# Second attention: the row maxima of both heads put into the query image by one copy of the whole image

## The chip, the cores and the metric

The kernel runs on one core of a Trainium2 chip. It uses that core's five engines: TensorE (PE), VectorE (DVE), ScalarE (ACT), GpSimd (POOL) and SyncE (SP, which issues most DMAs). The metric is the device time of one execution in microseconds (us); less is better. The time before is 1266.02 us, the median of three runs (1265.98 to 1266.17).

## The reference

A small language-model tower over 2 sequences of 1024 tokens, 192 channels wide. Three convolutions over the one-hot tokens and a layer norm give h. Then come a first attention with 12 heads of 64, and a feed-forward block that has an attention of its own with 12 heads of 16. The change touches only that second attention. Cut to what matters:

```python
nl = _ln(x[:B2], n1l_g, n1l_b); ns = _ln(x[B2:], n1s_g, n1s_b)
a_large = _attn_branch(nl, w_qkv, w_proj, b_proj, H, C)
a_small = sum(gumbel_weights[i] * _attn_branch(ns, ..., H // ALPHA[i], C // ALPHA[i]) for i in range(3))
x = x + concatenate([a_large, a_small])          # then the MLP branches, in the same manner

def _attn_branch(...):                           # hd = 16, N = 1024 tokens, H = 12
    a = softmax(einsum('bhnd,bhmd->bhnm', q, k) * hd ** -0.5)
    o = einsum('bhnm,bhmd->bhnd', a, v)          # then masked heads, w_proj, b_proj
```

The softmax is taken with the row maximum subtracted, and the kernel keeps near-fp32 precision by splitting operands into a high and a low part of type fp32r.

## The kernel before

**Images.** For each of the 12 pairs of heads (6 pairs in each of 2 batches) a *query image* `q2p(n)` and a *key image* `k2p(n)` lie in SBUF, 128 rows x 1024 columns, fp32r. Each head of the pair has 64 rows: high part, low part, a block that begins at row 32 of the 64, and the high part again (in the key image the block's counterpart is rows of ones, so what stands in the query image's rows 32 and 33 is added to every score). Rows 32 and 33 are zero when the image is loaded and later receive minus the row maximum, as a high and a low part. The images rotate through three buffers.

**The work on a pair, in TensorE's program (L1463 to L1500).**
- `b2_job` (L1385, matmul L1394): scores with queries as rows, one head and half the keys at a time, into one of three PSUM banks. DVE reduces each bank to a maximum (`row_max2`, L1046), 32 reduces a pair. These run 22 half-steps (`AHEAD`) ahead of the softmax, so they belong to a later pair.
- `split_max2` (DVE, L1053 to L1059) turns the maxima of a pair into a high and a low bfloat16 part in `MZ`, a 128 x 128 tile per key block whose other columns are zero.
- `m2_job` (L1409, here "M"): eight matmuls of an `MZ` tile against a bfloat16 identity turn the maxima into rows, in PSUM rows 32, 33, 96 and 97.
- `rows_of_maximum` (ACT, L765): two copies of 2 rows x 1024 columns, one a head, write these rows into the query image.
- `c2_job` (L1418, matmul L1426): scores with keys as rows, maximum already subtracted; ACT takes the exponential (L791); `pv2` (L1431, L1440) multiplies with the values.

One pair has eight steps `s_`, each with four `b2_job`, four `c2_job` matmuls (two pieces for ACT) and one `pv2`. TensorE executes its program in the written order. M, the pieces of scores and the later scaling rows share a ring of two PSUM slots of two banks each (`slot(k)`, list `RING`); before a slot is written again `slot_free(k)` waits for the reader of the entry two places earlier. M for pair n+1 is placed at the start of the last step of pair n, so the second score piece of that step takes M's slot and waits for the copies:

```python
elif kind == "M":
    pe.wait_ge(m_written, 2 * (RING[k - 2][1] + 1))
```

M for pair 0 stands alone ahead of the first step (L1473).

**Where the identities are.** `identF` (fp32) and `identB` (bfloat16) are made at the start. `W2LC`, fp32r, 4 x 192 columns, holds weights of the first attention in all its columns early on, and weights of the second attention in columns 0 to 3 x 192 later. The `MZ` columns 0 and 1 are written in the first attention. DVE's order at the turn from the first to the second attention is in `before1` (L1008): the last reciprocal, the last scaling of outputs, then additions of the projection to `HT`.

Of the kernel before, what the change touches and what calls it, by code (L numbers as in the profile page):

```python
# [10 lines left out]
ACT = mybir.ActivationFunctionType  # L11
AX = mybir.AxisListType

P = 128
# [3 lines left out]
C = 192  # L18
# [3 lines left out]
HALF = S // 2  # L22
# [17 lines left out]
def tower(nc, a, out):  # L40
    with ExitStack() as ctx:
        def sb(name, shape, dt=F32):
            return ctx.enter_context(nc.sbuf_tensor(name, shape, dt))

        def sem(name):
            return ctx.enter_context(nc.semaphore(name))
# [18 lines left out]
        W2LC = sb("W2LC", [P, 4 * C], F32R)  # L65
        WP1 = sb("WP1", [P, 2, PAIRS, C])
        WP2 = sb("WP2", [MROW, B, 2, C])
        MZ = sb("MZ", [P, 2, KB, P], BF16)
# [2 lines left out]
        NM2 = sb("NM2", [P, 2, KB, 2])  # L71
        DRO = sb("DRO", [P, 3 * HALF])
        RQ = sb("RQ", [P, 2 * P])
        REC, ORAW = [DRO[:, i * HALF:(i + 1) * HALF] for i in range(2)]
        spread = sb("spread", [4 * H, 2 * 4, MROW])
        identF = sb("identF", [P, P])
# [36 lines left out]
        def q2p(n):  # L113

            return QK[:, (n % 3) * 2 * S:(n % 3) * 2 * S + S]

        def k2p(n):

            return QK[:, (n % 3) * 2 * S + S:(n % 3) * 2 * S + 2 * S]
# [8 lines left out]
        def slot(k):  # L128

            return PS[:, 4 + 2 * (k % 2):6 + 2 * (k % 2), :]  # L130
# [52 lines left out]
        def proj_bank(t):  # L183
            return PS[:, (0, 1, 4, 5, 6, 7, 0, 1, 4, 5, 6, 7, 0, 1, 2, 3)[t], 0:C]
# [72 lines left out]
        loaded2 = [sem(f"loaded2_{i}") for i in range(3)]  # L257
        b2_ready = sem("b2_ready")
        row2 = sem("row2")
        nm2_done = sem("nm2_done")  # L260
        mz2_hi = sem("mz2_hi")
        mz2_ready = sem("mz2_ready")
# [2 lines left out]
        m_written = sem("m_written")  # L265
# [82 lines left out]
        RING = []  # L348
# [12 lines left out]
        def exps_up_to(k):  # L361
            return sum(key[0] == "C" for key in RING[:k + 1])
# [7 lines left out]
        def _(sp):  # L370
# [31 lines left out]
            def spread_rec(u):  # L402
# [4 lines left out]
                for q in range(4):  # L407
                    for e in range(2):
                        at = D1 * (q // 2) + 32 * e
                        sp.dma_start(REC[at:at + 32, 2 * P * (q % 2):2 * P * (q % 2) + 2 * P], RQ[32 * q:32 * q + 32, :])\  # L410
                            .then_inc(rec_spread, 16)
# [212 lines left out]
        def _(act):  # L624
# [94 lines left out]
            for u in range(NU):  # L719
                for i in range(KB):  # L720
                    if i == KB - 1 and u + 1 < NU:
                        max_rows(u + 1)
                    k, g = RING1_NO["C", u, i], KB * u + i
# [41 lines left out]
            def rows_of_maximum(n):  # L765

                k = RING_NO["M", n]
                act.wait_ge(ring_ready, k + 1)
                for e in range(2):
                    at = 64 * e + 32  # L770
                    nc.scalar.activation(q2p(n)[at:at + 2, :].rearrange("p (x n) -> p x n", x=2), slot(k)[at:at + 2, :, :],  # L771
                                         ACT.Copy).then_inc(m_written, 1)

            def copy_o2(n):
                act.wait_ge(pv2_done, KB * (n + 1))
# [3 lines left out]
                nc.scalar.activation(O2S[n % 2], PS[:, 3, :], ACT.Copy).then_inc(o2_copied, 1)  # L779

            rows_of_maximum(0)
            for s_ in range(STEPS):
                n, i = s_ // KB, s_ % KB
                if i == KB - 1 and n < NPAIR - 1:
                    rows_of_maximum(n + 1)
                for hh in range(2):
                    k = RING_NO["C", s_, hh]
                    act.wait_ge(ring_ready, k + 1)
                    if hh == 0 and s_ >= 3:
                        act.wait_ge(pv2_done, s_ - 2)  # L790
                    nc.scalar.activation(prob2(s_)[:, :, HALF * hh:HALF * hh + HALF], slot(k), ACT.Exp).then_inc(exp_done, 1)  # L791
                if i == 0 and n > 0:
                    copy_o2(n - 1)
# [15 lines left out]
        def _(dve):  # L809
# [154 lines left out]
            def recip(u):  # L964
                dve.wait_ge(aux_ready, AUX_NO["D", u] + 1)
                if u:
                    dve.wait_ge(rec_spread, 128 * u)
                nc.vector.reciprocal(RQ[:, :], AUX[:, 0:2 * P]).then_inc(rec_done, 1)  # L968

            def outputs(u):  # L970
                b, p, odd = UNITS[u]
                dve.wait_ge(o_copied, u + 1)
                dve.wait_ge(rec_spread, 128 * (u + 1))
                for lo in range(2):
                    half = lo if odd == 0 else 1 - lo
                    rows_ = slice(D1 * lo, D1 * lo + D1)
                    nc.vector.tensor_tensor(OT[rows_, b, p, half, :], ORAW[rows_, :], REC[rows_, :], ALU.mult)\
                        .then_inc(ot_done, 1)
# [29 lines left out]
            def before1(j, g):  # L1008
                if (j, g) == (3, 1):
                    recip(NU - 1)  # L1010
                    outputs(NU - 1)
                for t in range(4 * g, 4 * g + 4):
                    dve.wait_ge(proj_ready, t + 2)
                    note_used(nc.vector.tensor_tensor(HT[:, t, :], proj_bank(t), HT[:, t, :], ALU.add))
                dve.wait_ge(proj_used, used[0])
# [3 lines left out]
            def note_used(ins):  # L1019
                used[0] += 1  # L1020
                ins.then_inc(proj_used, 1)
            dve.wait_ge(ht_ready, 1)
            layer_norms(1, before1)
            def part_low(n):

# [106 lines left out]
        def _(pe):  # L1132
# [3 lines left out]
            for t in range(TB):  # L1136
                pe.matmul(PS[:, t // 2, 256 * (t % 2):256 * (t % 2) + C], QK[0:CONV_ROWS, P * t:P * t + P], WS,
                          start=True, stop=True).then_inc(conv_out, 1)
# [3 lines left out]
            for p in range(PAIRS):  # L1142
                mm = pe.matmul(PS[:, 7, 0:C], bvc[:, p:p + 1].broadcast_to([P, P]), WP1[:, 0, p, :],
                               start=(p == 0), stop=(p == PAIRS - 1))
# [182 lines left out]
            for t in range(TB):  # L1327
# [10 lines left out]
                for p in range(PAIRS):  # L1338
                    mm = pe.matmul(proj_bank(t), OT[:, b, p, half, P * blk:P * blk + P], WP1[:, half, p, :],  # L1339
                                   start=(p == 0), stop=(p == PAIRS - 1))  # L1340
# [56 lines left out]
            def slot_free(k):  # L1397

                if k < 2:
                    return  # L1400
                kind = RING[k - 2][0]
                if kind == "C":
                    pe.wait_ge(exp_done, exps_up_to(k - 2))
                elif kind == "M":
                    pe.wait_ge(m_written, 2 * (RING[k - 2][1] + 1))
                else:
                    pe.wait_ge(scaled, SCALE_NO[RING[k - 2][1:]] + 1)

            def m2_job(n):  # L1409
                k = RING_NO["M", n]  # L1410
                pe.wait_ge(mz2_ready, n + 1)
                slot_free(k)
                for i in range(KB):
                    mm = pe.matmul(slot(k)[:, i // 4, P * (i % 4):P * (i % 4) + P], MZ[:, n % 2, i, :], identB[:, :],
                                   start=True, stop=True)
                mm.then_inc(ring_ready, 1)

            def c2_job(s_, hh, e):  # L1418

                n, i, k = s_ // KB, s_ % KB, RING_NO["C", s_, hh]  # L1420
                if e == 1:
                    if i == 0 and hh == 0:
                        pe.wait_ge(m_written, 2 * (n + 1))
                    slot_free(k)
                at = slice(64 * e, 64 * e + 64)
                mm = pe.matmul(slot(k)[:, e, :], k2p(n)[at, P * i:P * i + P], q2p(n)[at, HALF * hh:HALF * hh + HALF],  # L1426
                               start=True, stop=True)
                if e == 0:
                    mm.then_inc(ring_ready, 1)
# [14 lines left out]
            def spread2(b, g):  # L1444

                k = RING_NO["S", b, g]
                pe.wait_ge(rec2_done, 1 if b == 0 else 2 + g)
                slot_free(k)
                for q in range(4):
                    mm = pe.matmul(slot(k)[0:MROW, q // 2, 256 * (q % 2):256 * (q % 2) + 256],  # L1450
                                   spread[:, 4 * g + q, :], R2T[b and 1 + g][:, :], start=True, stop=True)
                mm.then_inc(ring_ready, 1)
# [12 lines left out]
            for w in range(AHEAD):  # L1465
# [4 lines left out]
                elif w < 16:  # L1470
                    v2_tile(w)
            pe.wait_ge(q2_high, 16 + TB)
            m2_job(0)  # L1473
            for s_ in range(STEPS):
                n, i = s_ // KB, s_ % KB
                w = AHEAD + 2 * s_
                if i == KB - 1 and n < NPAIR - 1:
                    m2_job(n + 1)
                for hh in range(2):
                    for e in range(2):  # L1480
                        if w + hh < BJOBS:
                            b2_job(2 * (w + hh) + e)
                        c2_job(s_, hh, 1 - e)
                if s_ > 0:
                    pv2(s_ - 1)
                if s_ in SCALE_AT:
                    spread2(*SCALE_AT[s_])
                if n == NPAIR - 1:
                    if i == 0:
                        pe.wait_ge(row2, 2 * BJOBS)  # L1490
                        pe.wait_ge(scaled, 2)
                    if i < 6:
                        proj2(i)
# [36 lines left out]
            for g in range(4):  # L1530
# [10 lines left out]
                for tb in range(4):  # L1541
# [3 lines left out]
                    for e in evals:  # L1545
                        w = WF2[:, 0 if g < 2 else e + 1]
                        for m in range(FB):
                            mm = pe.matmul(PS[:, 4 + tb, 0:KEEP[e]], HB[:, e, m, P * tb:P * tb + P],  # L1548
                                           w[:, C * m:C * m + KEEP[e]], start=(e == 0 and m == 0),
                                           stop=(e == evals[-1] and m == FB - 1), skip_group_check=True)  # L1550
# [85 lines left out]
```

## Time and profile before

| | |
|---|---|
| median of three runs | 1266.02 us |
| the profiled execution | 1262.04 us, span 1260.0 us |
| mean granted TensorE clock | 0.962 of full speed |
| busy: PE / DVE / ACT / POOL | 1072.4 / 817.4 / 642.3 / 484.8 us |
| instructions | 14710 |

The second attention's steps run from about 823 to 1115 us of the span. "Busy" for TensorE is modelled from instruction records, so its share does not say that it runs at its peak. A wait is attributed to what released it last. In the rows below, a line of several instructions in a row is merged: "x8" are eight records, and the time is that of the whole line. A fp32 matmul leaves two records for one instruction; bfloat16 and fp32r matmuls leave one.

### The profile page before, as it was taken

To read this page: it belongs to the slowest core of one execution; us is meant where nothing else is said; L and a number is where in the kernel's file an instruction comes from. 1 tells how busy PE (TensorE), PEld (TensorE's weight loads), DVE (VectorE), ACT (ScalarE), POOL (GpSimd) and SP (SyncE) were. 2 spreads that over 40 slices of the span, in tenths; PEclk is the share of its full clock that TensorE was granted. 3 is DMA by queue.
4 is the path that set the end of the run, shared out by engine and by line. 5 is a ranking of instruction groups with operands and counts; after the bars stand their busy time and mean duration, and the time that the engine had idled before them with its cause. 6 is when DMAs were issued, how large, how long until landed. Compare 5 with 4: busy or idle time off the path is not lost.

```text
span 1260.0 us, 14710 instructions
## 1 busy us (share of the span) xinstructions
PE 1072.4 (85%) x5516; PEld 615.9 (49%) x5516; DVE 817.4 (65%) x1190; ACT 642.3 (51%) x781; POOL 484.8 (38%) x244
## 2 busy tenths in 40 slices
PE   2557999989999999989999966988888878866998
PEld 2446545545554545545554664532222323325888
DVE  4754687787687787787775253978888887525000
ACT  2344545544554455445544223277788776825233
POOL 3130767667667766666776226220000000004300
PEclk9889999999999999999999987989999999978999
DMA  5934111111211211111110007501111111000000
GB/s 137 124 88 146 34 42 42 51 50 29 64 26 51 58 36 48 53 33 52 51 29 23 15 23 245 181 34 42 40 62 51 40 39 39 10 24 0 26 13 14
DMA packets 45314, 68.11 MB, mean 54 GB/s; under 512 B 11238, under 2 KB 32041, under 8 KB 45017
## 3 DMA queue, kind: packets, MB, share of 16 engines
q1 hardware_dynamic: 32700, 60.89, 18.2%
q10 hardware_dynamic: 12544, 6.29, 1.7%
q8 instruction: 44, 0.72, 0.3%
q14 instruction: 26, 0.21, 0.1%
HBM read 26.15 MB, written 20.45 MB: 37 GB/s over the span
## 4 chain that ended last, share of the span: by engine, by line
PE 65%; DVE 22%; ACT 5%; issue 4%; SPq 2%; POOL 1%; DMA 1%; ACTq 0%; DVEq 0%; POOLq 0%
PE PS L1285 13%; PE PS L1236 7%; PE PS L1440 7%; DVE MC L1046 6%; DVE MC L955 6%; PE PS L1394 6%; PE PS L1270 5%; PE PS L1204 4%; PE PS L1271 4%; PE PS L1548 4%; PE PS L1511 3%; DVE RQ L968 3%; PE PS L1339 2%; DVE WL L936 2%; PE PS L1171 1%
## 5 line engine op out<-in xcount | busy, mean ns | idle before, releaser
L575 POOL TENSOR_TENSOR PA<-PA 128x1024 f32<-128x1024 f32 x140 | 332.4, 2374 | 100.8 <-ACT PA L728 91.4
L955 DVE TENSOR_REDUCE MC<-PS 128x1 f32<-128x1024 f32 x192 | 233.5, 1216 | 134.0 <-PE PS L1236 133.4
L728 ACT ACTIVATE PA<-PS 128x1024 f32<-128x1024 f32 x192 | 196.7, 1026 | 179.4 <-PE PS L1271 179.3
L1046 DVE TENSOR_REDUCE MC<-PS 128x1 f32<-128x512 f32 x384 | 239.2, 683 | 52.1 <-PE PS L1394 52.1
L791 ACT ACTIVATE PA<-PS 128x1024 f32<-128x1024 f32 x192 | 194.0, 1024 | 63.0 <-PE PS L1426 60.9
L1285 PE MATMUL PS<-PA,V 128*64 128x512 f32 x768 | 186.2, 605 | 0.4 <-ACT DRO L710 0.3
L1394 PE MATMUL PS<-QK 64*128 64x512 f32 x384 | 142.7, 464 | 39.3 <-DVE MC L1046 27.6
L1270 PE MATMUL PS<-QK 128*128 128x512 f32 x384 | 160.9, 419 | 0.2 <-ACT QK L703 0.2
L1236 PE MATMUL PS<-QK 128*128 128x512 f32 x384 | 127.8, 414 | 37.2 <-DVE MC L955 37.2
L1271 PE MATMUL PS<-QK 128*128 128x512 f32 x384 | 152.1, 396 | 0.0
L1426 PE MATMUL PS<-QK 64*128 64x512 f32 x384 | 134.6, 464 | 18.6 <-ACT QK L771 15.8
L538 POOL COPY BIG<-BIG 128x256 f32<-128x256 f32 x12 | 4.8, 402 | 358.9 <-ACT BIG L662 358.9
L1394 PEld LDWEIGHTS PS<-QK 64*128 64x128 f32 x384 | 65.3, 191 | 149.1 <-DVE MC L1046 116.7
L1440 PE MATMUL PS<-PA,BIG 128*17 128x512 f32 x768 | 105.5, 623 | 0.0
L1270 PEld LDWEIGHTS PS<-QK 128*128 128x128 f32 x384 | 72.3, 188 | 65.2 <-issue 47.0
L1236 PEld LDWEIGHTS PS<-QK 128*128 128x128 f32 x384 | 65.8, 188 | 76.8 <-DVE MC L955 43.3
L572 POOL TENSOR_TENSOR PA<-PA 128x1024 f32<-128x1024 f32 x24 | 57.4, 2391 | 94.3 <-ACT PA L728 94.3
L1285 PEld LDWEIGHTS PS<-PA,V 128*64 128x64 f32 x768 | 46.4, 136 | 90.4 <-issue 77.6
L1271 PEld LDWEIGHTS PS<-QK 128*128 128x128 f32 x384 | 72.6, 189 | 11.9
L946 DVE SCALAR_TENSOR_TENSOR QK<-PS,qkb,QK 64x512 fp32r<-64x512 f32 x96 | 72.1, 751 | 6.5 <-ACT QK L697 3.4
L697 ACT ACTIVATE QK<-PS,qkb 64x512 fp32r<-64x512 f32 x96 | 65.5, 682 | 20.8 <-PE PS L1204 16.9
L1426 PEld LDWEIGHTS PS<-QK 64*128 64x128 f32 x384 | 59.4, 190 | 31.6 <-ACT QK L771 21.0
(161 smaller groups left out, 1358.9 us busy)
## 6 DMA issues: line engine op xcount, KB each, us to landing
QK<-QK SPq DMA_DIRECT2D x48, 256.0 KB, 2.9
VD<-BIG ACTq DMA_DIRECT2D x16, 384.0 KB, 3.2
V<-VD SPq DMA_DIRECT2D x12, 512.0 KB, 3.9
DRO<-RQ SPq DMA_DIRECT2D x192, 32.0 KB, 1.8
QK<-QI SPq DMA_DIRECT2D x12, 512.0 KB, 3.7
QK<-KI SPq DMA_DIRECT2D x12, 512.0 KB, 4.6
KI<-PA SPq DMA_DIRECT2D x12, 384.0 KB, 5.1
QI<-QK SPq DMA_DIRECT2D x6, 384.0 KB, 4.0
```

The source lines that it names most:

```text
L575: nc.gpsimd.tensor_tensor(psum_of(u), prob(g), psum_of(u), ALU.add).then_inc(psum_step, 1)
L728: nc.scalar.activation(prob(g).rearrange("p (x n) -> p x n", x=2), slot(k), ACT.Exp, scale=D1 ** -0.5)\
L791: nc.scalar.activation(prob2(s_)[:, :, HALF * hh:HALF * hh + HALF], slot(k), ACT.Exp).then_inc(exp_done, 1)
L955: nc.vector.tensor_reduce(MC[:, u % 2, i:i + 1], B1, AX.XY, ALU.max, negate=True).then_inc(rowmax, 1)
L1046: nc.vector.tensor_reduce(MC2[:, n % 2, i, e, hh:hh + 1], PS[:, (2 * w + e) % 3, :], AX.X, ALU.max)\
L1236: mm = pe.matmul(B1[:, hh, :], q1_of(u)[:, P * i:P * i + P], k1_of(u)[:, HALF * hh:HALF * hh + HALF], start=True, stop=True)
L1270: pe.matmul(slot(k)[:, hh, :], k1_of(u)[:, P * i:P * i + P], q1_of(u)[:, cols], start=True, stop=False)
L1271: mm = pe.matmul(slot(k)[:, hh, :], k2_of(u)[:, P * i:P * i + P], q2_of(u)[:, cols], start=False, stop=True)
L1285: mm = pe.matmul(psO[D1 * lo:D1 * lo + D1, :], V1[:, g % 2, i, D1 * odd:D1 * odd + D1], prob(KB * u + i)[:, HALF * half:HALF * half + HALF ...
L1394: pe.matmul(PS[:, t % 3, :], q2p(n)[at, P * i:P * i + P], k2p(n)[at, HALF * hh:HALF * hh + HALF], start=True, stop=True).then_inc(b2_ready, 1)
L1426: mm = pe.matmul(slot(k)[:, e, :], k2p(n)[at, P * i:P * i + P], q2p(n)[at, HALF * hh:HALF * hh + HALF], start=True, stop=True)
L1440: mm = pe.matmul(PS[at:at + V2W, 3, :], V2[:, b, i, h + e, :], prob2(s_)[:, e, HALF * half:HALF * half + HALF], start=(i == 0), stop=(i == ...
```

## The change

For each pair, M first sends the query image itself through an identity into the two banks (two matmuls of 128 x 512 columns, one a bank, that begin the accumulation), and the eight `MZ` matmuls add to what they left. ACT then copies all 128 rows x 1024 columns back into the query image in one instruction, in place of two copies of two rows. `slot_free` moves ahead of the wait for the maxima. The semaphore `m_written` counts one a pair in place of two. The identity is fp32r and lies in the free last columns of `W2LC`; DVE writes it once, in `before1` at (3, 1), and there also clears columns 0 and 1 of `MZ`, since all rows are now added to.

```diff
+        identR = W2LC[:, 3 * C:3 * C + P]
...
-                for e in range(2):
-                    at = 64 * e + 32
-                    nc.scalar.activation(q2p(n)[at:at + 2, :].rearrange("p (x n) -> p x n", x=2), slot(k)[at:at + 2, :, :],
-                                         ACT.Copy).then_inc(m_written, 1)
+                nc.scalar.activation(q2p(n).rearrange("p (x n) -> p x n", x=2), slot(k), ACT.Copy).then_inc(m_written, 1)
...
                     outputs(NU - 1)
+                    nc.vector.tensor_copy(identR, identF[:, :]).then_inc(ident_ready, 1)
+                    nc.vector.memset(MZ[:, :, :, 0:2], 0.0).then_inc(ident_ready, 1)
...
-                    pe.wait_ge(m_written, 2 * (RING[k - 2][1] + 1))
+                    pe.wait_ge(m_written, RING[k - 2][1] + 1)
...
             def m2_job(n):
                 k = RING_NO["M", n]
+                slot_free(k)
+                pe.wait_ge(ident_ready, 2)
+                for hh in range(2):
+                    pe.matmul(slot(k)[:, hh, :], identR, q2p(n)[:, HALF * hh:HALF * hh + HALF],
+                              start=True, stop=False, skip_group_check=True)
                 pe.wait_ge(mz2_ready, n + 1)
-                slot_free(k)
                 for i in range(KB):
                     mm = pe.matmul(slot(k)[:, i // 4, P * (i % 4):P * (i % 4) + P], MZ[:, n % 2, i, :], identB[:, :],
-                                   start=True, stop=True)
+                                   start=False, stop=(i % 4 == 3), skip_group_check=True)
                 mm.then_inc(ring_ready, 1)
```

On TensorE the place is the start of the last step of a pair: `pv2` of the step before, M, then the step's score matmuls, with the waits in brackets. Before (L1440 `pv2`, L1414 M, L1394 `b2_job`, L1426 `c2_job`):

```order
L1440 MATMUL PS<-PA,BIG 17x512 x3
L1414 MATMUL PS<-identB,MZ 128x128 [waits exp_done,mz2_ready]
L1414 MATMUL PS<-identB,MZ 128x128 x7
L1394 MATMUL PS<-QK 128x512 [waits row2]
L1426 MATMUL PS<-QK 128x512 [waits exp_done]
```

The same place after (`pv2` is L1445 now, M is L1415 and L1419, `b2_job` L1395, `c2_job` L1431):

```order
L1445 MATMUL PS<-PA,BIG 17x512 x3
L1415 MATMUL PS<-QK,W2LC 128x512 [waits ident_ready,exp_done]
L1415 MATMUL PS<-QK,W2LC 128x512
L1419 MATMUL PS<-identB,MZ 128x128 [waits mz2_ready]
L1419 MATMUL PS<-identB,MZ 128x128 x7
L1395 MATMUL PS<-QK 128x512 [waits row2]
L1431 MATMUL PS<-QK 128x512 [waits exp_done]
```

Two 128 x 512 matmuls are new ahead of M's eight; nothing else of TensorE's order moves.

On ACT the place is between the exponentials of two pairs. Before (L771 the copies of the maxima, L791 exponentials, L779 a copy of outputs):

```order
L791 ACTIVATE PA<-PS 128x2x512 x14
L771 ACTIVATE QK<-PS 2x1024 x2
L791 ACTIVATE PA<-PS 128x2x512 x4
L779 ACTIVATE BIG<-PS 128x512
L791 ACTIVATE PA<-PS 128x2x512 x12
```

After (L771 the one copy, L790 exponentials, L778 the copy of outputs):

```order
L790 ACTIVATE PA<-PS 128x2x512 x14
L771 ACTIVATE QK<-PS 128x1024
L790 ACTIVATE PA<-PS 128x2x512 x4
L778 ACTIVATE BIG<-PS 128x512
L790 ACTIVATE PA<-PS 128x2x512 x12
```

One instruction stands where two stood.

## Rows read from the trace of the kernel before

**Rows 1.** Chain of waits, 936 to 945 us: start, us, what
```profile
937.12 0.98 PE PS L1440 x8
938.11 0.57 PE PS L1414 x8
938.72 1.02 issue
939.74 1.02 ACT QK L771
940.81 0.51 PE PS L1426 x2
941.53 0.98 PE PS L1440 x8
942.98 0.70 DVE MC L1046
```

**Rows 2.** Timeline, DVE, same step: start, us, [idle before <- releaser]
```profile
933.10 0.23 DVE L1059 TENSOR_TENSOR MZ<-NM,MZ 128x16 bf16<-128x16 f32 x1
...
935.88 2.48 DVE L1046 TENSOR_REDUCE MC<-PS 128x1 f32<-128x512 f32 x4 [0.20 <-PE PS L1394]
939.12 1.89 DVE L1046 TENSOR_REDUCE MC<-PS 128x1 f32<-128x512 f32 x3 [0.76 <-PE PS L1394]
941.57 0.69 DVE L1046 TENSOR_REDUCE MC<-PS 128x1 f32<-128x512 f32 x1 [0.56 <-PE PS L1394]
```

**Rows 3.** Timeline, PE and ACT, same step
```profile
936.15 2.07 ACT L791 ACTIVATE PA<-PS 128x1024 f32<-128x1024 f32 x2 [0.62 <-PE PS L1426]
...
938.70 2.06 ACT L771 ACTIVATE QK<-PS 2x1024 fp32r<-2x1024 f32 x2 [0.48 <-PE PS L1414]
...
940.81 0.51 PE L1426 MATMUL PS<-QK 64*128 64x512 f32 x2 [1.26 <-ACT QK L771]
```

**Rows 4.** Timeline, PE in the first attention: five 128x128 loads, each with 512 columns
```profile
300.36 0.47 PE L1204 MATMUL PS<-XAh,WH 128*128 128x512 f32 x1
300.66 0.40 PE L1204 MATMUL PS<-XAl,WH 128*128 128x512 f32 x1
...
301.14 0.40 PE L1204 MATMUL PS<-XC,WH 128*128 128x512 f32 x1
301.37 0.40 PE L1204 MATMUL PS<-XC,WL 128*128 128x512 f32 x1
```

**Rows 5.** Timeline, PEld, of the same matmuls
```profile
301.14 0.19 PEld L1204 LDWEIGHTS PS<-XC,WL 128*128 128x128 f32 x1
```

**Rows 6.** Timeline, PE at half clock
```profile
757.67 0.63 PE L1361 MATMUL PS<-XAl,QK 128*96 128x512 f32 x1
...
758.10 0.63 PE L1361 MATMUL PS<-XAh,QK 128*96 128x512 f32 x1
```

**Rows 7.** Windows: us, PE, PEld, DVE, ACT, POOL busy, PEclk, DMA, GB/s
```profile
818.00:820.00 2.00, 2.00 (x11) 1.28 (x10) 1.82 (x4) 0.04 (x1) 2.00 (x1) 0.50 0.00 0
...
870.00:871.00 1.00, 1.00 (x8) 0.00 (x0) 0.14 (x1) 0.59 (x1) 0.00 (x0) 0.50 0.56 82
...
990.00:991.00 1.00, 1.00 (x6) 0.50 (x4) 0.00 (x0) 0.00 (x0) 0.00 (x0) 0.50 0.76 262
```

**Rows 8.** Timeline, ACT: where the copies of successive pairs begin
```profile
866.57 2.06 ACT L771 ACTIVATE QK<-PS 2x1024 fp32r<-2x1024 f32 x2 [0.48 <-PE PS L1414]
...
891.39 2.06 ACT L771 ACTIVATE QK<-PS 2x1024 fp32r<-2x1024 f32 x2 [0.48 <-PE PS L1414]
...
915.05 2.06 ACT L771 ACTIVATE QK<-PS 2x1024 fp32r<-2x1024 f32 x2 [0.48 <-PE PS L1414]
```

**Rows 9.** Timeline at the turn of the attentions
```profile
727.93 18.29 PE L1339 MATMUL PS<-WP,BIG 128*128 128x192 f32 x96 [3.94 <-DVE BIG L977]
...
736.51 0.36 DVE L1014 TENSOR_TENSOR HT<-PS,HT 128x192 f32<-128x192 f32 x1 [1.42 <-PE PS L1339]
```

**Rows 10.** One line: the cast to the bfloat16 identity, duration ns
```profile
L903 DVE CAST identB<-identF x1: 227/227/227, 17.3 to 17.3; 128x128 bf16<-128x128 f32 x1
```

More of the change, by code:

```diff
@@ L259, in tower @@
         row2 = sem("row2")
+        ident_ready = sem("ident_ready")
         nm2_done = sem("nm2_done")
@@ L1422, in c2_job @@
                     if i == 0 and hh == 0:
-                        pe.wait_ge(m_written, 2 * (n + 1))
+                        pe.wait_ge(m_written, n + 1)
                     slot_free(k)
```

## The prediction

> **What bounds the kernel now.** I read the chain of waits first, to see whether the two copies lie on the path that ends last, and then the timeline of the same step, to see who else waits. The chain shows one turn from pair to pair [rows 1]: `pv2` on TensorE (0.98 us), the eight M matmuls (0.57), the first copy (written as "issue", 1.02), the second copy (1.02), the score matmul that waited for them, `pv2`, and only then a DVE reduce. So both copies are on the path, one behind the other. In an ordinary step the chain goes from a reduce to TensorE and back, and ACT is not on it. The timeline says the same from the other side: TensorE stands 1.26 us until the second copy has ended [rows 3], because the score matmul in M's slot waits for it and everything behind that matmul in TensorE's written order waits too, two `b2_job` and a `pv2` included. DVE is short of banks for that reason, 0.76 us ahead of its first reduce of the step and 0.56 ahead of the fourth [rows 2]. A copy of two rows takes as long as an exponential over 128 rows: 2.06 us for two against 2.07 [rows 3]. The number of rows costs nothing; the number of instructions does.
>
> **What is removed.** One of two copies a pair: 2.06 us for the two [rows 3], so 1.03 for one. The copy that stays is 128 x 1024 from two banks, the form of the exponentials, which begin 1.03 to 1.04 apart (2.07 for two) [rows 3]. Gain: 1.03 us a pair.
>
> **What is added on TensorE.** Two matmuls of a 128 x 128 fp32r stationary against 512 columns, between `pv2` and the eight M matmuls. TensorE has no gap there: `pv2` and M follow each other at 938.10 [rows 1], so nothing hides them. The nearest rows are a run of the same form in the first attention. The first of a run is 0.30 us ahead of the second, later ones step by 0.23 [rows 4]. I take 0.30 + 0.23 = 0.53, rounded to 0.54 for a step of 0.24. The lowest bound is two steps of 0.23, the first load being hidden as the load ahead of M was: 0.46. The highest with rows behind it is both loads in the open: 2 x (0.23 + 0.19) = 0.84 [rows 4, 5]. I take 0.54, since the rows show exactly this form in a run. The accumulation itself adds no instruction: M stays eight matmuls.
>
> **Net for a pair.** 1.03 - 0.54 = 0.49 us (bounds 0.57 and 0.19).
>
> **The new waits.** The maxima are ready at 933.10 + 0.23 = 933.33 [rows 2] and M begins at 938.10 [rows 1], so that wait is long over. `slot_free` waits for the first exponential of the row at 936.15, over at about 937.2 [rows 3], before `pv2` ends. The identity is written some 90 us before its first use. Behind these waits stand the step's `b2_job` and, through them, DVE; since all three are satisfied I count nothing.
>
> **What is late next.** Both engines' chains shift by the same amount, which I check because DVE has little slack. DVE's first reduce of the step moves from 939.12 to 939.66, and four reduces in a row take 2.48 [rows 2], so DVE is free at 942.14. TensorE's side brings the next step's first reduce from 942.98 [rows 1] to 942.98 - 0.49 = 942.49. DVE is ready 0.35 us before that, so the gain passes through. TensorE's own wait shrinks from 1.26 to about 0.2 us.
>
> **Pairs.** Eleven M stand inside the steps: 11 x 0.49 = 5.4 us. The twelfth, for pair 0, runs at half clock, a granted clock of 0.50 [rows 7]. There 512 columns step by 0.43 us [rows 6], so the two cost about 0.93 and the gain is 1.03 - 0.93 = 0.1. Sum so far 5.5 us.
>
> **The clock.** Two of the turns are longer than the others. From 866.57 to the next copies at 891.39 is 24.82 us, the pair after that takes 23.66 [rows 8], 1.16 more. In that pair the granted clock falls to 0.50, the lower of the two levels, and it does so again at 990 [rows 7]. Before the first fall TensorE had stood for the copies, as in every turn [rows 3]. With about 1 us of that wait filled or gone (0.54 us of added matmuls and an earlier end of the copy) I expect both falls to go: 2 x 1.16 = 2.3 us.
>
> **DVE's two new instructions.** A cast of 128 x 128, 0.227 us by the same cast to bfloat16 [rows 10], and a memset of 128 x 32, which I price as the small DVE write of 0.23 us [rows 2]. They delay additions to `HT` by at most 0.46 us. TensorE has 18.29 us of projection matmuls from 727.93 on, and DVE waits 1.42 us for it inside that stretch [rows 9], so they cost nothing. With that cover gone it would be 0.46 us once.
>
> **Sum.** 5.5 + 2.3 = 7.8 us. The profiled execution of 1262.04 us (span 1260.0) would become 1254.2. The median of the runs shown is 1266.02, 4.0 above the profiled one; I carry that difference over unchanged and predict 1266.02 - 7.8 = 1258.2 us. What the 4.0 are, the profile does not show. If three more falls of the clock were in them (3 x 1.16 = 3.5) and these went too, the time would be 1254.7.
>
> **Rivals.**
> - *The clock falls stay.* The new matmuls are short, and the wait for DVE ahead of the first reduce grows. Against: TensorE is then busy in a stretch where it stood. Time: 1266.02 - 5.5 = 1260.5.
> - *The loads of the identity are not hidden.* A pass over all 128 rows cannot then overlap a load, and each load of 0.19 us [rows 5] stands in the open: 0.54 + 0.38 = 0.92 a pair, a gain of 0.11, 11 times, 1.2 us; with the falls gone too 1266.02 - 1.2 - 0.1 - 2.3 = 1262.4. Against: the load beginning at 301.14 lies beside the 512 columns that begin at 301.14, and the next columns follow 0.23 later [rows 4, 5], less than load and columns one after the other would take (0.42).
>  The Trainium skill, page "TensorE: Matmul & The Clock Gate", section "The mechanism", speaks for this rival: "LDWEIGHTS overlaps with in-flight MATMULs only when row_grp differs". By that rule all loads here conflict, since the identity fills every row group. This case's trace disagrees, with its steps of 0.23 us for full-height loads, and I follow the trace.
> - *DVE takes the place of ACT.* If the reduces of the turn ended after 942.98, nothing would be gained: 1266. For: DVE is busy 2.48 of about 2.7 us in an ordinary step, with only 0.20 idle [rows 2]. Against: the 0.35 us of slack above would have to be missed by 0.5 more.
> - *Slower: the clock falls at every turn.* Place: the steps behind M. Price: 1.16 us for each fall [rows 8]. For: both falls seen lie behind an M. Against: TensorE is busier there after the change. To be slower by 2.5 us, (5.5 + 2.5) / 1.16 = 7 more turns than now would have to fall; with all twelve, ten more, it is 1266.02 - 5.5 + 11.6 = 1272.1.
> - *The change does not do what it says*, for instance because the two passes are executed as fp32, in several passes like `pv2`, whose four matmuls leave eight records [rows 1]. Both operands are declared fp32r, so I hold it for unlikely. With each pass doubled, 1.0 us a pair, the gain is nil.
>
> **How the numbers follow.** Forecast, 1258.2: 0.55 (own range 1254.7 to 1259.5). Falls stay, one or both: 0.22. Loads in the open: 0.06. DVE in the way or the passes double: 0.11. Slower: 0.06. This measurement can tell about 0.2%, 2.5 us, from no change, so "faster" means below 1263.5: the first three cases, 0.83. "Same" is 0.11 and "slower" 0.06. The range of 1254.7 to 1262.4 holds the first three cases, little less than 0.8 with their tails; I use 1254.5 and 1262.5.
>
> **What would show it.** Right: one 128 x 1024 copy a turn of 1.02 us, beginning about 0.54 later after `pv2` than now; TensorE's wait on it near 0.2 us; ordinary turns of 23.66 - 0.49 = 23.17 us; no clock of 0.50 between 830 and 1100 us. Wrong: the step from the first identity pass to the second over 0.4 us (loads in the open), DVE never idle in the turn, turns as long as before, or falls of the clock behind more of the M.

## The result, and the profile after

The changed kernel takes 1255.82 us, the median of five runs (1254.26 to 1256.34). The ratio to the kernel before, timed beside it, is 0.9925, 95% interval 0.9913 to 0.9936: about 9.5 us or 0.75% faster. The prediction was 1258.2 us, range 1254.5 to 1262.5. The profiled execution went from 1262.04 to 1254.26 us, its span from 1260.0 to 1252.2. Executions of one program differ in where the granted clock falls and in their time (the kernel before ranges from 1261.3 to 1267.7 us over all comparisons), and the profiled execution of the kernel before is one of its shorter ones, so the medians lie further apart than the two profiles.

The chain of waits of the changed kernel at a turn from pair to pair, to be held against [rows 1] (start, us, what; `pv2` is L1445, the passes L1415, M's eight matmuls L1419, the copy L771, `c2_job` L1431):

```profile
933.78 0.98 PE PS L1445 x8
934.76 0.67 PE PS L1415 x2
935.43 0.48 PE PS L1419 x8
935.93 1.04 ACT QK L771
937.01 0.59 PE PS L1431 x2
937.74 0.98 PE PS L1445 x8
939.18 0.70 DVE MC L1047
```

One copy stands where two stood, and the two passes stand ahead of M. The timeline of TensorE, and below it of DVE, in the same turn, beside [rows 2, 3] (start, us, then in brackets the idle time before and its releaser):

```profile
934.70 0.73 PE L1415 MATMUL PS<-QK,W2LC 128*128 128x512 f32 x2
935.27 0.62 PE L1419 MATMUL PS<-identB,MZ 128*128 128x128 bf16 x8
935.82 0.49 PE L1395 MATMUL PS<-QK 64*128 64x512 f32 x1
...
937.01 0.59 PE L1431 MATMUL PS<-QK 64*128 64x512 f32 x2 [0.23 <-ACT QK L771]
```

```profile
936.35 2.48 DVE L1047 TENSOR_REDUCE MC<-PS 128x1 f32<-128x512 f32 x4 [1.33 <-PE PS L1395]
939.18 1.29 DVE L1047 TENSOR_REDUCE MC<-PS 128x1 f32<-128x512 f32 x2 [0.35 <-PE PS L1395]
```

From the first pass to M it is 935.27 - 934.70 = 0.57 us. TensorE's wait for the copy is 0.23 us, where it was 1.26 [rows 3]. DVE's two gaps of 0.76 and 0.56 us [rows 2] have become one of 1.33 ahead of the step and none inside it; the next step's first reduce waits 0.35, the slack that had been worked out, so the reduces did not take the copies' place. Where the copies of successive pairs begin, beside [rows 8]:

```profile
866.38 1.02 ACT L771 ACTIVATE QK<-PS 128x1024 fp32r<-128x1024 f32 x1 [1.05 <-PE PS L1419]
...
889.58 1.02 ACT L771 ACTIVATE QK<-PS 128x1024 fp32r<-128x1024 f32 x1 [1.05 <-PE PS L1419]
...
1005.46 1.02 ACT L771 ACTIVATE QK<-PS 128x1024 fp32r<-128x1024 f32 x1 [1.05 <-PE PS L1419]
...
1082.18 1.02 ACT L771 ACTIVATE QK<-PS 128x1024 fp32r<-128x1024 f32 x1 [0.87 <-PE PS L1419]
```

The turn from 866.38 to 889.58, one of the two long ones in the kernel before, takes 23.20 us; the plain turn, one without scaling steps, takes 23.18 on average (seven of them are 162.27 us up to the copy at 1005.46). In windows (us, then busy time of PE, PEld, DVE, ACT, POOL, granted clock, DMA share, GB/s), the stretches behind M that had fallen to the lower level [rows 7] now stay at full clock, but it falls in other places:

```profile
866.00:871.00 5.00, 4.46 (x35) 1.88 (x35) 3.85 (x7) 3.99 (x5) 0.00 (x0) 1.00 0.35 111
...
990.00:995.00 5.00, 4.36 (x36) 1.61 (x32) 4.57 (x9) 3.71 (x5) 0.00 (x0) 1.00 0.09 18
...
1020.00:1022.00 2.00, 2.00 (x12) 0.63 (x6) 0.56 (x1) 0.60 (x1) 0.00 (x0) 0.50 0.01 1
1046.00:1048.00 2.00, 2.00 (x10) 0.28 (x10) 1.68 (x3) 1.02 (x1) 0.00 (x0) 0.57 0.00 0
```

In the kernel before these two later stretches ran at full clock, while its last steps did not (same columns):

```profile
1018.00:1022.00 4.00, 3.38 (x24) 1.12 (x26) 3.80 (x7) 3.31 (x4) 0.00 (x0) 1.00 0.12 26
...
1108.00:1112.00 4.00, 3.21 (x14) 0.94 (x14) 0.74 (x1) 1.74 (x2) 0.00 (x0) 0.54 0.02 4
```

The spans differ by 7.8 us, and the copies' starts divide them. In the kernel before the other starts on which this rests are

```profile
842.92 2.06 ACT L771 ACTIVATE QK<-PS 2x1024 fp32r<-2x1024 f32 x2 [0.48 <-PE PS L1414]
...
1010.79 2.06 ACT L771 ACTIVATE QK<-PS 2x1024 fp32r<-2x1024 f32 x2 [0.48 <-PE PS L1414]
...
1086.40 2.06 ACT L771 ACTIVATE QK<-PS 2x1024 fp32r<-2x1024 f32 x2 [0.30 <-PE PS L1414]
```

and in the changed one, besides those above, 843.19 for pair 1:

| stretch | before, us | after, us | difference |
|---|---|---|---|
| start of the span to the copies for pair 1 | 842.92 | 843.19 | +0.27 |
| seven plain turns | 167.87 | 162.27 | -5.60 |
| three turns with scaling steps | 75.61 | 76.72 | +1.11 |
| last copies to the end of the span | 173.60 | 170.02 | -3.58 |

The seven plain turns hold 7 x 0.47 = 3.3 us of the exchange and 2.3 us of the two falls that went. The three turns with scaling should have gained 1.4 us and lost 1.1, because of two falls that were not there before and that cost 2.5 us: in a second profile of the changed kernel, which has neither, these turns take 74.24 us (copies at 1005.67 and 1079.91), 1.37 less than before. In the last stretch 1.0 us is the copy that the last pair no longer has; the remaining 2.5 us go with the fall of before, from 1108 to 1116 us, which has no counterpart.

### The profile page after: what moved, and what is told of

The parts are those of the page before. It is cut to its first block, busy times and chain, and to the rows that moved or that the text cites. A ratio compares the mean times of both kernels' runs of the same rounds, so it can differ in the third digit from the quotient of the medians.

```text
span 1252.2 us, 14748 instructions
## 1 busy us (share of the span) xinstructions
PE 1076.8 (86%) x5540; PEld 619.6 (49%) x5540; DVE 816.2 (65%) x1192; ACT 629.4 (50%) x769; POOL 484.4 (39%) x244
## 4 chain that ended last, share of the span: by engine, by line
PE 65%; DVE 23%; ACT 5%; issue 3%; SPq 2%; POOL 1%; DMA 1%; ACTq 0%; DVEq 0%; POOLq 0%
PE PS L1286 13%; PE PS L1237 7%; PE PS L1445 7%; DVE MC L1047 6%; DVE MC L954 6%; PE PS L1395 6%; PE PS L1271 5%; PE PS L1205 4%; PE PS L1272 4%; PE PS L1553 4%; DVE RQ L967 3%; PE PS L1516 3%; PE PS L1340 2%; DVE WL L935 2%; PE PS L1172 1%
## 5 line engine op out<-in xcount | busy, mean ns | idle before, releaser
L790 ACT ACTIVATE PA<-PS 128x1024 f32<-128x1024 f32 x192 | 194.4, 1024 | 62.6 <-PE PS L1431 60.8
L1395 PE MATMUL PS<-QK 64*128 64x512 f32 x384 | 142.6, 463 | 39.8 <-DVE MC L1047 27.9
L1431 PE MATMUL PS<-QK 64*128 64x512 f32 x384 | 134.5, 459 | 6.1 <-ACT QK L771 3.4
L1395 PEld LDWEIGHTS PS<-QK 64*128 64x128 f32 x384 | 65.2, 190 | 149.3 <-DVE MC L1047 118.8
L1445 PE MATMUL PS<-PA,BIG 128*17 128x512 f32 x768 | 103.6, 612 | 0.8 <-ACT PA L790 0.8
L1431 PEld LDWEIGHTS PS<-QK 64*128 64x128 f32 x384 | 60.0, 188 | 18.2 <-ACT QK L771 8.6
```

The lines of the kernel that those rows point to most:

```text
L1395: pe.matmul(PS[:, t % 3, :], q2p(n)[at, P * i:P * i + P], k2p(n)[at, HALF * hh:HALF * hh + HALF], start=True, stop=True).then_inc(b2_ready, 1)
L1445: mm = pe.matmul(PS[at:at + V2W, 3, :], V2[:, b, i, h + e, :], prob2(s_)[:, e, HALF * half:HALF * half + HALF], start=(i == 0), stop=(i == ...
```

## The experiments

"Turn" is the time from the copies of one pair to those of the next, where no fall of the clock lies between, read from each profile. The kernel before has 23.65 us (842.92 to 866.57), the changed one 23.18. Medians are of the timed runs, ratios are to the kernel before, timed beside each.

| kernel | turn, us | median, us | ratio and interval |
|---|---|---|---|
| changed kernel | 23.18 | 1255.82 | 0.9925 (0.9913 to 0.9936) |
| e1: passes, two copies | 24.22 | 1271.78 | 1.0056 (1.0039 to 1.0073) |
| e2: one copy, no passes | 22.62 | 1248.63 | 0.9875 (0.9855 to 0.9894) |
| e3: changed, M ahead of `pv2` | 23.23 | 1254.98 | 0.9927 (0.9910 to 0.9944) |
| e4: before, M ahead of `pv2` | 23.19 | 1257.38 | 0.9948 (0.9928 to 0.9968) |
| e5: e3 and two `b2_job` early | 23.35 | 1259.60 | 0.9953 (0.9936 to 0.9970) |
| e6: changed, M between the pieces | 22.75 | 1249.66 | 0.9890 (0.9870 to 0.9910) |
| e7: before, M between the pieces | 23.18 | 1257.93 | 0.9951 (0.9939 to 0.9964) |

**e1, the passes alone.** The changed kernel with the two copies put back:

```diff
-                nc.scalar.activation(q2p(n).rearrange("p (x n) -> p x n", x=2), slot(k), ACT.Copy).then_inc(m_written, 1)
+                for e in range(2):
+                    at = 64 * e + 32
+                    nc.scalar.activation(q2p(n)[at:at + 2, :].rearrange("p (x n) -> p x n", x=2), slot(k)[at:at + 2, :, :],
+                                         ACT.Copy).then_inc(m_written, 1)
```

> The two identity passes stay, but ACT copies two rows for each head as before: the cost of the passes alone. Theory (each pass pair stands on the path at 0.57 us and nothing hides it): a turn without a fall of the clock is 23.65 + 0.57 = 24.22 us, eleven turns 6.3 us and 0.9 for the first pair at half clock, so about 1273 us, or 1271 if the two falls behind M go because TensorE is busier there. Rival (the passes are hidden in a wait, all of the gain comes from ACT): turn 23.65, time 1266. Rival on the clock (the falls come from TensorE's stand of over 1 us for the copies, not from how busy it is): falls behind M stay.

The turn is 24.22 us, as the first theory had it. TensorE's timeline in one turn (passes L1418, M L1422, the waiting piece L1434):

```profile
942.86 0.73 PE L1418 MATMUL PS<-QK,W2LC 128*128 128x512 f32 x2
943.44 0.62 PE L1422 MATMUL PS<-identB,MZ 128*128 128x128 bf16 x8
...
946.21 0.50 PE L1434 MATMUL PS<-QK 64*128 64x512 f32 x2 [1.26 <-ACT QK L773]
```

The passes take 0.58 us and TensorE's wait for two copies is 1.26 us again. Nothing hides the passes.

**e2, the copy alone.** The changed kernel without the passes; M's matmuls begin their banks again:

```diff
-                for hh in range(2):
-                    pe.matmul(slot(k)[:, hh, :], identR, q2p(n)[:, HALF * hh:HALF * hh + HALF],
-                              start=True, stop=False, skip_group_check=True)
...
-                                   start=False, stop=(i % 4 == 3), skip_group_check=True)
+                                   start=True, stop=True)
```

> One copy of 128 rows, without the identity passes: the image receives M's rows and zeros, so the scores lack the query (left out: the query part of the scores). The gain of the copy alone. Theory: a turn is 23.65 - 1.03 = 22.62 us; eleven of them and the first pair give 12.3 us, with falls of the clock gone 2.3 more: 1251.4 to 1253.7 us. Rival (DVE's 0.35 us of slack is used up and takes over): turn not below 22.8 us, and DVE without idle time ahead of its reduces in the turn.

The turn is 22.62 us, 1.03 below before, which is half of the 2.06 us that the two copies take [rows 3]. Two copies of two rows and one of 128 rows, in the kernel before and here (all instructions of the line, ns min/median/max), have one price an instruction:

```profile
L771 ACT ACTIVATE QK<-PS x24: 1015/1017/1017, 820.0 to 1087.4; 2x1024 fp32r<-2x1024 f32 x24
```

```profile
932.59 1.02 ACT L771 ACTIVATE QK<-PS 128x1024 fp32r<-128x1024 f32 x1 [0.48 <-PE PS L1416]
```

With e1 the exchange is settled: +0.57 and -1.03 make -0.46, and the change measures -0.47. DVE did not take over.

**e3 and e4, M ahead of `pv2`.** The same move in the changed kernel and in the kernel before:

```diff
-                if i == KB - 1 and n < NPAIR - 1:
-                    m2_job(n + 1)
                 for hh in range(2):
...
+                if i == KB - 2 and n < NPAIR - 1:
+                    m2_job(n + 1)
                 if s_ > 0:
                     pv2(s_ - 1)
```

> The changed kernel with M (passes and eight matmuls) moved ahead of pv2 of the step before. Theory (a turn is a loop of TensorE and DVE; without the copy's wait it is an ordinary step of 2.69 us plus 1.13 for M and 0.16 for its slot): TensorE no longer waits for the copy, but waits for DVE in its place, turn 23.18 within 0.1 us, time unchanged at 1255.8 within 1.5. Rival (the 0.23 to 0.66 us that TensorE still waits for the copy is to be had): turn 22.5 to 22.9 us, 1248 to 1253 us.

> The kernel before, with two copies and no passes, and M moved ahead of pv2 of the step before, so that pv2 runs while ACT copies. Theory (what counts is TensorE's wait, not the number of copies): M 0.56 us ahead of pv2, the wait for the copies shrinks from 1.26 to about 0.6 us, turn 22.95 us, 0.7 below before, less than the changed kernel's 23.18; time 1256 to 1258 us. Rival (ACT's program is the path whatever the order: its copies end the turn): turn 23.65, 1266 us.

e3 came out as its theory said: turn 23.23, time unchanged. DVE stands 1.51 us for banks, where it stood 1.33 in the changed kernel, and TensorE then waits 0.31 us for DVE, where it waited 0.23 for the copy (DVE's timeline, then TensorE's):

```profile
937.21 1.29 DVE L1047 TENSOR_REDUCE MC<-PS 128x1 f32<-128x512 f32 x2 [1.51 <-PE PS L1395]
```

```profile
936.67 0.50 PE L1395 MATMUL PS<-QK 64*128 64x512 f32 x1
...
937.95 0.49 PE L1395 MATMUL PS<-QK 64*128 64x512 f32 x1 [0.31 <-DVE MC L1047]
937.95 0.49 PE L1431 MATMUL PS<-QK 64*128 64x512 f32 x1
938.38 1.05 PE L1445 MATMUL PS<-PA,BIG 128*17 128x512 f32 x8
```

e4 beat its rival but missed its size: 23.19 in place of 22.95. TensorE's timeline in e4 (M L1414, `pv2` L1440, the waiting piece L1426):

```profile
936.49 0.61 PE L1414 MATMUL PS<-identB,MZ 128*128 128x128 bf16 x8 [0.19 <-ACT PA L791]
937.03 1.05 PE L1440 MATMUL PS<-PA,BIG 128*17 128x512 f32 x8
...
939.53 0.51 PE L1426 MATMUL PS<-QK 64*128 64x512 f32 x2 [0.55 <-ACT QK L771]
```

The wait for the copies is 0.55 us, near the 0.6 expected, but I had left out the 0.19 us for the slot, which would be most of the miss of 0.24. So moving eight matmuls, with both copies kept, brings a plain turn as much as the change does; the timed ratio, 0.9948 against 0.9925, does not show quite as much, and why is open. With M at that place the exchange of one copy for the passes is worth nothing (23.23 against 23.19): a copy saved is only worth what TensorE waits for it.

**e5, feeding DVE early.** e3, with the first `b2_job` of the coming step ahead of the passes and the second behind them:

```diff
+                for t in early[:1]:
+                    b2_job(t)
                 for hh in range(2):
                     pe.matmul(slot(k)[:, hh, :], identR, q2p(n)[:, HALF * hh:HALF * hh + HALF],
                               start=True, stop=False, skip_group_check=True)
+                for t in early[1:]:
+                    b2_job(t)
```

> The changed kernel with M ahead of pv2 of the step before, and the first two b2_job of the coming step put in between: one ahead of the identity passes, one behind them, so that DVE has two banks to reduce while TensorE works on M and pv2. Theory (what is left of the turn is DVE without banks, 1.51 us where M stands ahead of pv2, and TensorE's own work): DVE's longest idle time in the turn falls from 1.51 to about 0.5 us, a turn takes 23.23 - 0.53 = 22.7 us, ten turns gain 5.3 us, time 1249.5 to 1251. Rival (the turn is bound by TensorE's instructions or by the copy on ACT): turn 23.2 us, time 1255.

A miss: the turn is longer, 23.35, the median 1259.60 us, and DVE's gap comes after the two early reduces, 1.49 us. TensorE's timeline says why (`b2_job` L1395, passes L1417, M L1423, `c2_job` L1435, `pv2` L1449):

```profile
937.52 0.50 PE L1395 MATMUL PS<-QK 64*128 64x512 f32 x1
937.95 0.73 PE L1417 MATMUL PS<-QK,W2LC 128*128 128x512 f32 x2
938.61 0.49 PE L1395 MATMUL PS<-QK 64*128 64x512 f32 x1
939.04 0.62 PE L1423 MATMUL PS<-identB,MZ 128*128 128x128 bf16 x8
...
940.57 0.73 PE L1435 MATMUL PS<-QK 64*128 64x512 f32 x3
...
941.47 1.05 PE L1449 MATMUL PS<-PA,BIG 128*17 128x512 f32 x8
```

Each early `b2_job` costs 0.43 us until the full-height instruction behind it (937.52 to 937.95, 938.61 to 939.04), 0.86 us for the two. That is not because they stand alone: a `b2_job` with a `c2_job` beside it on the other 64 rows also takes 0.43 us until the `pv2` behind it (937.95 to 938.38 in e3, above). The coming step, with two matmuls less, takes 0.90 us (940.57 to 941.47) where it took 1.71 in e3 (936.67 to 938.38), so it gives 0.81 back. TensorE is no sooner through, and DVE's gap has only moved.

**e6 and e7, M between the two score pieces.** The ring's order becomes piece, M, piece, and ACT's copy stands between the two exponentials; e6 is the changed kernel with this, e7 the kernel before:

```diff
+            RING.append(("C", s_, 0))
             if s_ % KB == KB - 1 and s_ < STEPS - 1:
                 RING.append(("M", s_ // KB + 1))
-            RING += [("C", s_, 0), ("C", s_, 1)]
+            RING.append(("C", s_, 1))
...
                     for e in range(2):
+                        if hh == 1 and e == 0 and i == KB - 1 and n < NPAIR - 1:
+                            m2_job(n + 1)
                         if w + hh < BJOBS:
```

> The changed kernel with M (passes and eight matmuls) between the two score pieces of the last step, and the one copy between their exponentials; the order of slots follows. TensorE then does M while it would wait for DVE and for the first exponential, and no pair of matmuls is torn apart. Theory (the turn costs what TensorE cannot put into those waits): from one step's start to the next 3.28 us in place of 3.96, turn 23.18 - 0.68 = 22.5 us, eleven turns 7.5 us, 1247.5 to 1249.5 us, and no wait for the copy. Rival (M is on the path at its full 1.1 us wherever it stands, as ahead of pv2): turn 23.2 us, 1255.

> The same place in the kernel before: two copies, no passes. Theory (here the second copy holds up the second exponential, and the piece after it waits for its slot): 0.4 us a turn more than with one copy, turn 22.9 us, 1252 to 1255 us; so the single copy is worth less than half of what it is worth at the old place. Rival (the copies are hidden by then and the passes cost their 0.57): turn below the other kernel's, 22.0 to 22.4 us.

e6 is the fastest of the kernels that leave nothing out: turn 22.75, median 1249.66 us, ratio 0.9890, against 0.9925 for the change. Its TensorE and DVE in one turn:

```profile
940.04 0.73 PE L1416 MATMUL PS<-QK,W2LC 128*128 128x512 f32 x2
940.62 0.62 PE L1420 MATMUL PS<-identB,MZ 128*128 128x128 bf16 x8
941.17 0.50 PE L1396 MATMUL PS<-QK 64*128 64x512 f32 x1
941.26 0.64 PE L1432 MATMUL PS<-QK 64*128 64x512 f32 x2
```

```profile
939.91 1.29 DVE L1048 TENSOR_REDUCE MC<-PS 128x1 f32<-128x512 f32 x2 [0.21 <-PE PS L1396]
941.70 1.29 DVE L1048 TENSOR_REDUCE MC<-PS 128x1 f32<-128x512 f32 x2 [0.50 <-PE PS L1396]
```

TensorE does the passes and M while DVE has two banks to reduce, the wait for the copy is gone, and DVE's gaps are 0.50 and, a little later, 0.44 us in place of 1.33 and 0.35. The step's end came 3.5 us after its start and not 3.28, so 0.43 us of the expected 0.68 a turn were had. In e7 the turn is 23.18 and the median 1257.93 us, above the 22.9 and the 1252 to 1255 of its theory. The difference between the two came as said: with M at this place the exchange is worth 0.43 us a turn, for 0.4 expected.

**Clock.** The kernel before, the changed one and e1 once more, for second profiles:

> The kernel before once more, for a second profile of its clock. Theory (a fall of the clock behind M comes from TensorE's stand of 1.26 us for the copies, in those turns where the chip looks at the wrong moment): one to four of the twelve turns are longer than 23.65 us by about 1.2, with a granted clock of 0.50 in them; others are 23.65 within 0.05. Rival (the two falls of the first profile were chance and have nothing to do with M): falls elsewhere, none behind M.

> The changed kernel once more, for a second profile of its clock. Theory: no fall behind any M outside the scaling steps, where TensorE waits for DVE; turns 23.18 within 0.05. Rival: falls behind M as in the kernel before.

> The passes with two copies once more, for a second profile of its clock. Theory (the stand for the copies decides, and the passes do not shorten it): falls behind M in one to four turns again, turns of 24.22 us otherwise. Rival (busier TensorE is enough): no fall behind M outside the scaling steps.

The kernel before gave 1264.72 us (ratio to its own other runs 0.9993, 0.9980 to 1.0006), the changed one 1255.58 us (0.9928, 0.9907 to 0.9948), e1 1271.39 us in its single run. In the second profile of before two plain turns are long again, and at the same pairs (867.36 to 892.18, 24.82 us; 986.74 to 1011.54, 24.80). The falls at 1068 and 1092 lie behind an M as well, in turns with scaling steps. Windows:

```profile
24.00:48.00 24.00, 5.61 (x21) 4.87 (x22) 22.14 (x92) 5.20 (x13) 5.56 (x7) 0.50 0.78 84
868.00:872.00 4.00, 2.74 (x14) 0.55 (x13) 2.36 (x4) 3.33 (x4) 0.00 (x0) 0.78 0.17 55
988.00:992.00 4.00, 3.15 (x15) 1.16 (x17) 1.74 (x3) 2.73 (x3) 0.00 (x0) 0.72 0.38 102
1068.00:1072.00 4.00, 4.00 (x21) 1.29 (x24) 2.01 (x4) 2.21 (x3) 0.00 (x0) 0.57 0.02 4
1092.00:1096.00 4.00, 4.00 (x16) 1.36 (x16) 3.48 (x4) 2.87 (x4) 0.00 (x0) 0.57 0.02 4
```

In the second profile of the changed kernel no plain turn is long, and the scaling steps kept their clock too; it fell once in the last steps, from 1101 to 1105 us, and the span is 1252.1 us, against 1252.2 in the first:

```profile
1018.00:1022.00 4.00, 2.62 (x18) 0.99 (x18) 3.79 (x7) 2.06 (x3) 0.00 (x0) 1.00 0.06 11
```

e1 had one long plain turn in its first profile (870.28 to 895.65, 25.37 us) and none in its second. I had expected one to four there again. So a busier TensorE alone, with the stand of 1.26 us kept, does not end the falls behind M; with one long turn in 14, against four in 14 in the kernel before, it may make them rarer, which two profiles do not settle. In the kernels whose stand for the copies is 0.56 us or less (the changed one twice, and e2 to e7) none of the 56 plain turns is long. That speaks for the stand as what the falls behind M need, but elsewhere its length does not decide. Of the two falls in the first profile of the changed kernel, the one at 1018 lies behind a stand of 1.62 us for a reduce that waits behind DVE's reciprocal, the one at 1046 behind a stand of only 0.61 us (TensorE's timeline):

```profile
1018.83 0.68 PE L1395 MATMUL PS<-QK 64*128 64x512 f32 x1 [1.62 <-DVE MC L1047]
...
1045.34 0.49 PE L1431 MATMUL PS<-QK 64*128 64x512 f32 x1 [0.61 <-DVE BIG L1068]
```

The kernel before stands 1.61 us at the first of these places, without a fall in either profile, and every plain turn of the changed kernel has a stand of about 0.70 us for a reduce, without a fall. What picks the stand is left open.

## Why the prediction was right, point by point

- **The path.** Right. The copies were on it, and taking one away gave its full 1.03 us (e2).
- **The passes.** Right in mechanism, 6% too small: 0.57 us and not 0.54, net 0.47 a turn and not 0.49. The rows of the first attention were good stand-ins, the exposed first load included. The rival with both loads in the open would have shown 0.92. The bullet of the Trainium skill that the prediction quotes, on its page "TensorE: Matmul & The Clock Gate", section "The mechanism" (loads overlap only across different row groups), is not borne out as it stands: two full-height passes and the change to M took 0.57 us, with loads of 0.19. The same section also lets a load go ahead that targets the background weight buffer; the 0.57 us do not contradict that, and no run here shows which buffer a load goes to.
- **Pair 0.** Not settled. From its copies to the next it is 22.96 us before and 22.85 after, but the agreement of this 0.11 with the 0.1 predicted is chance: that stretch holds pair 1's passes, and pair 0's stand ahead of it. They take 1.02 us (818.12 to 819.14) for the 0.93 predicted. The first copies begin at 819.96 and 820.65 us in the two profiles of the kernel before, so a term of 0.1 cannot be read there.
- **DVE's slack.** Right: 0.35 us worked out, 0.35 idle in the trace.
- **DVE's two new instructions.** They take 0.227 and 0.072 us. No wait on them appears on TensorE, and the first copy began 0.38 us later, less than the passes ahead of it take at half clock.
- **The clock.** Right for the two falls named, 2.3 us, in both profiles. Of its two reasons, a wait filled with matmuls and a shorter wait, the second was enough in e2, which has no passes and a stand of 0.22 us: none of its seven plain turns is long. Wrong as a term of the sum: the prediction held the clock constant elsewhere, and its sign of no clock of 0.50 between 830 and 1100 us was not met. Two falls came at scaling steps in the profiled execution, and one near the end of the attention went. They nearly cancelled, so that the span fell by exactly the 7.8 us of the sum; the agreement to the tenth is luck.
- **The 4.0 us between profile and median.** The prediction carried them over and named further falls of the clock as an upside. The second profile of before shows such falls: 1264.94 us, 2.9 more than the first, with falls at 1068 and 1092, behind waits of 1.25 and 1.71 us for the copies, that the first profile lacks. But 0.8 of the 2.9 stand ahead of the copies for pair 1, where the clock is at half from 24 to 48 us and the change does nothing. The measured gain of 9.5 us lies between the 7.8 of the forecast and the 11.3 of that upside; which falls make up the rest is not shown.

## What to carry to other kernels

Where an engine's wait for a small result ends last, price that result by instructions, not by rows: one copy of a whole image can beat two of two rows, even if another engine must first pass the image through. Then ask whether the wait need be on the path at all: moving eight matmuls ahead of `pv2` gave as much a turn as the exchange, and the exchange at a better place (e6) gave nearly as much again. A matmul that is moved to feed a waiting engine has to be priced at its new place, with what its old place gives back: in e5 that was 0.86 us for 0.81.

## What the runs showed of the hardware

- A ScalarE copy of 2 x 1024 elements took 1.017 us and one of 128 x 1024 took 1.025 (medians of 24 and of 12).
- A 64-row fp32r matmul with 512 columns took 0.43 us until a full-height one behind it, alone (e5) or with a partner on the other 64 rows (e3).
- A fall of the granted clock to 0.50 made a plain turn 1.16 us longer. It came in 4 of 14 plain turns where TensorE stood 1.26 us for the copies, in 1 of 14 with the same stand and the passes added, and in none of 56 with a stand of 0.56 us or less; at scaling steps it also came behind 0.61 us.
